# Attention on TensorE: a group's value products moved to directly ahead of the next group's transposes

## What was changed

On TensorE the value products of group g - 1 stand between the first fill and the transposes of group g; the last group's stand where they stood. On VectorE the scaling by the inverse sums becomes a function, called for group g - 1 behind the inversions and ahead of the copies of the transposed probabilities. On ScalarE the high part of group g - 1 moves from ahead of the early weight cast to behind the queries' copy.

```diff
--- before.py
+++ after.py
@@ -1120,6 +1120,9 @@
         for g in range(NG):
             first, second, third = FILL[g]
             fill(first)
+            if g:
+                weigh(g - 1, 0)
+                weigh(g - 1, 1)
             transposes(g, 0)
             transposes(g, 1)
             fill(second)
@@ -1128,8 +1131,8 @@
             sums_turned(g, 0)
             sums_turned(g, 1)
             fill(third)
-            weigh(g, 0)
-            weigh(g, 1)
+        weigh(NG - 1, 0)
+        weigh(NG - 1, 1)
         pe.wait_ge(scored, 2 * NG)
         project_out(1, range(0, 1), range(2, 4))
         project_out(1, range(1, 2), range(0, 1))
@@ -1212,11 +1215,11 @@
             first, second, third = FILL[g]
             exps(g, 0)
             exps(g, 1)
-            if g:
-                attended_high(g - 1)
             for u in CAST_EARLY.get(g, ()):
                 weight_high(nc, act, M, S, u)
             leave_all("Q", first)
+            if g:
+                attended_high(g - 1)
             for u in CAST_LATE.get(g, ()):
                 weight_high(nc, act, M, S, u)
             act.wait_ge(r_filled, 2 * g + 2)
@@ -1307,6 +1310,13 @@
             nc.vector.tensor_copy(pt[c][:, :, :].rearrange("p (b h) q -> p b (h q)", b=2),
                                   banks[:, S_BANK[2 * c]:S_BANK[2 * c] + 2, TOK:2 * TOK]).then_inc(pt_ready, 1)
 
+        def attended(g):
+            dve.wait_ge(pv_filled, 2 * g + 2)
+            dve.wait_ge(r_out, g + 1)
+            if g:
+                dve.wait_ge(a_low, g)
+            tt(att, banks[:, PV, 0:TOK], rT[:, :], ALU.mult).then_inc(att_ready, 1)
+
         def attended_low(g):
             dve.wait_ge(a_high, g + 1)
             stt(M.AL[:, g, :], att, bias(BV, g), M.AH[:, g, :].bitcast(F32), ALU.add, ALU.subtract).then_inc(a_low, 1)
@@ -1322,6 +1332,8 @@
                 leave_k(name)
             invert(g, 0)
             invert(g, 1)
+            if g:
+                attended(g - 1)
             probs(g, 0)
             probs(g, 1)
             if g:
@@ -1330,11 +1342,7 @@
                 dve.wait_ge(nb_ready, g + 2)
                 score(g + 1, 0)
                 score(g + 1, 1)
-            dve.wait_ge(pv_filled, 2 * g + 2)
-            dve.wait_ge(r_out, g + 1)
-            if g:
-                dve.wait_ge(a_low, g)
-            tt(att, banks[:, PV, 0:TOK], rT[:, :], ALU.mult).then_inc(att_ready, 1)
+        attended(NG - 1)
         attended_low(NG - 1)
         dve.wait_ge(lb_high, 1)
         tt(lbl[:, :], lb[:, :], lbh[:, :].bitcast(F32), ALU.subtract).then_inc(lb_low, 1)
```

## The program it belongs to

```python
h = h + attn(layernorm(h))
# attn:
qkv = einsum("bsd,od->bso", x, w_qkv) + b_qkv
scores = einsum("bqhd,bkhd->bhqk", q, k) * scale + alibi   # causal
attn = softmax(scores, axis=-1)
out = einsum("bhqk,bkhd->bqhd", attn, v)
y = einsum("bsd,od->bso", out, w_out) + b_out
...
```

## Baseline

| | before |
|---|---|
| time, median of 3 (lowest to highest) | 210.79 us (210.79 to 211.21) |
| profiled execution: time / span of the slowest core | 210.8 / 209.1 us |
| TensorE busy (matmul / weight load) | 180.6 / 155.2 us |
| VectorE, ScalarE, GpSimd busy | 133.5, 140.8, 148.1 us |
| chain that ended last: TensorE's share | 76% |
| mean granted TensorE clock, this core | 0.966 |

### Its profile

How to read it: one execution, slowest core, us unless ns; L and a number is a source line. 1 busy time by engine, 2 the same in 40 slices (tenths; PEclk the granted TensorE clock), 3 DMA queues, 4 the chain that set the end, 5 groups by cost and what they waited for, 6 DMA issues and landing times.

```text
span 209.1 us, 4087 instructions; the slowest of 8 cores (208.0 to 209.1 us)
## 1 busy us (share of the span) xinstructions
PE 180.6 (86%) x1451; PEld 155.2 (74%) x1451; DVE 133.5 (64%) x401; ACT 140.8 (67%) x343; POOL 148.1 (71%) x127
## 2 busy tenths in 40 slices
PE   0095029976999999999999999999999999999995
PEld 0041025965998889997999998998877788888894
DVE  3999989877388790143456677787964463872511
ACT  6999987999787452736888599689769308630000
POOL 4000899999999999992749979998997954850000
PEclk9999856999799999999999999999999999999999
DMA  6980500000396033900399941820792014000202
GB/s 124 299 296 2 177 24 0 3 0 5 99 277 229 0 84 134 364 25 0 100 259 318 329 205 25 281 103 2 229 300 83 3 25 176 2 3 0 100 3 100
DMA packets 4628, 25.02 MB, mean 120 GB/s; under 512 B 640, under 2 KB 1024, under 8 KB 2048
## 3 DMA queue, kind: packets, MB, share of 16 engines
q1 hardware_dynamic: 4608, 24.76, 36.7%
HBM read 23.71 MB, written 1.05 MB: 118 GB/s over the span
## 4 chain that ended last, share of the span: by engine, by line
PE 76%; DVE 13%; ACT 6%; issue 2%; DMA 1%; DVEq 0%; ACTq 0%
PE banks L974 33%; PE banks L1038 11%; PE banks L1078 11%; PE banks L699 3%; PE banks L1002 3%; PE banks L993 3%; ACT h L607 2%; PE banks L1020 2%; PE banks L719 2%; PE banks L1059 2%; PE banks L1010 1%; PE banks L693 1%; PE banks L1095 1%; DVE banks L461 1%; DMA s_pack<-pack 1%
## 5 line engine op out<-in xcount | busy, mean ns | idle before, releaser
L179 POOL TENSOR_TENSOR w_low<-w_raw,w_high 128x512 fp32r<-128x512 f32 x72 | 97.4, 1392 | 13.7 <-ACT w_high L164 13.7
L164 ACT CAST w_high<-w_raw 128x2048 fp32r<-128x2048 f32 x20 | 37.7, 1897 | 0.6 <-DMA w_raw<-weights 0.6
L379 POOL TENSOR_TENSOR s_w<-s_g,s_e 128x512 f32<-128x512 f32 x16 | 21.9, 1390 | 17.9 <-DVE s_g L506 17.9
L974 PE MATMUL banks<-x_high,w_low 128*128 128x256 f32 x128 | 33.0, 294 | 0.0
L974 PE MATMUL banks<-x_high,w_high 128*128 128x256 f32 x128 | 31.4, 282 | 0.0
L1187 ACT ACTIVATE at_scores<-at_scores,at_minima 128x128 f32<-128x128 f32 x64 | 24.8, 389 | 5.9 <-DVE at_minima L1290 5.9
L719 PE MATMUL banks<-s_w,s_v 128*64 128x64 f32 x256 | 16.3, 288 | 10.9 <-DVE s_v L515 10.9
L974 PEld LDWEIGHTS banks<-x_high,w_low 128*128 128x128 f32 x128 | 24.3, 190 | 1.4 <-issue 1.2
L719 PEld LDWEIGHTS banks<-s_w,s_v 128*64 128x64 f32 x256 | 15.5, 211 | 13.1 <-issue 11.8
L974 PEld LDWEIGHTS banks<-x_high,w_high 128*128 128x128 f32 x128 | 24.4, 191 | 0.1
L974 PE MATMUL banks<-x_low,w_high 128*128 128x256 f32 x128 | 17.9, 282 | 0.0
(11 more groups left out here) (206 smaller groups left out, 415.7 us busy)
## 6 DMA issues: line engine op xcount, KB each, us to landing
w_raw<-weights SPq DMA_DIRECT2D x20, 1024.0 KB, 8.4
out<-ff_result SPq DMA_DIRECT2D x3, 256.0 KB, 2.1
ff_lora_a_gate<-la_gate SPq DMA_DIRECT2D x1, 544.0 KB, 8.2
at_out_b<-out_b SPq DMA_DIRECT2D x1, 512.0 KB, 4.1
ff_base_b<-base_b SPq DMA_DIRECT2D x1, 512.0 KB, 5.1
ff_lora_b<-lora_bt SPq DMA_DIRECT2D x1, 512.0 KB, 8.9
s_pack<-pack SPq DMA_DIRECT2D x1, 448.0 KB, 4.9
out<-ff_result SPq DMA_DIRECT2D x2, 128.0 KB, 1.8
```

Source lines behind the costliest of these rows:

```text
L164: nc.scalar.copy(M.high[k][:, :], M.raw[k][:, :]).then_inc(S.w_high, 1)
L179: ins = nc.gpsimd.tensor_tensor(out=M.low[k][:, piece], in0=M.raw[k][:, piece], in1=M.high[k][:, piece].bitcast(F32), op=ALU.subtract)
L379: ins = ptt(out=w[:, r, :, :, :], in0=spread(G[:, :, chunk(k)].rearrange("p c s -> p s c"), 3, NA), in1=spread(E[:, :, chunk(k)].rearrange ...
L974: ins = nc.tensor.matmul(*operands, start=(m == 0), stop=(m == ALL3 - 1))
```

## Timing with the edit

New time over old: 0.9984, so close to no change.

| | before | changed |
|---|---|---|
| time, median of 22 runs each (lowest to highest) | 211.09 us (210.58 to 212.08) | 210.68 us (210.31 to 211.21) |
| ratio, 95% interval | | 0.9984 (0.9977 to 0.9992) |
| TensorE busy (matmul / weight load) | 180.6 / 155.2 us | 180.2 / 154.8 us |
| first transposes to the end of the last value products | 67.36 us | 67.08 us |

What follows compares the result with a forecast made beforehand. TensorE was taken to bound the attention stretch. From 210.8 us, less 0.5 us for the seams of seven groups, the forecast was 210.3 us, 8 times in 10 between 209.2 and 211.1 us.

Steps and rivals of the forecast that it cites:

- TensorE bounds the stretch: Attention stretch, 88 to 172 us: the chain of waits is TensorE's own instructions, so only issue order and seams matter.
- the fourth step: VectorE and ScalarE should absorb the new order; VectorE's 0.43 us scaling runs during transposes, with 0.96 us idle before scores.
- The seam behind the value products: On TensorE, from narrow value products to projections: 24 projections take 3.06 us instead of 2.84, some 0.2 us.
- The seam becomes one from value products to transposes: On TensorE in seven of eight groups: worth 1.4 us if transposes start without the seam, nothing if it moves along.
- its likeness to the one from the scores to the turned sums: TensorE's narrow scores run into wide transposes of the sums with 0.12 us between weight loads, taken as nearest likeness.
- the 0.08 us: What each group keeps on TensorE by the scores' likeness, 0.5 us over seven groups.
- VectorE and ScalarE absorb the new order: VectorE's 0.43 us scaling runs while TensorE transposes, with 0.96 us idle later; ScalarE's high part is wanted after the copies.
- The way to slower: ScalarE's high part, behind a cast waiting for weights, comes late: 0.25 us in each of seven groups, giving 212.5 us.
- The largest chance, 0.46: Chance given to faster by over 0.2%; within 0.2% had 0.37, slower 0.17.

## Review

### Why the prediction was right, and which term was mis-sized

The main cause of the measured outcome, 210.68 against 211.09 us (ratio 0.9984, 0.9977 to 0.9992), is that the seam behind the narrow value products was moved and not removed. (A seam is the time by which a block on TensorE becomes longer because of the block ahead of it; the chain of waits is the chain of work that ended last.) Per group the projections gained 0.18 us (4.48 to 4.30) and the transposes, now behind the narrow block, lost 0.15 us (0.87 to 1.02). That leaves 0.03 us in each of the five middle groups; with 0.07 us in the last moved block and 0.01 in the first it makes 0.24 of the 0.28 us from the first transposes to the end of the last value products (67.36 to 67.08). With TensorE alone put back in its old order, the other engines in the new one, the same stretch took 67.35 us again. All eight cores show it: 67.32 to 67.36 us before, 67.06 to 67.08 changed, 67.33 to 67.37 with TensorE put back.

- *TensorE bounds the stretch, so its issue order and its seams alone can move the end.* It held for this change: the chain of waits in that stretch consists of TensorE's instructions alone, but for 0.04 us before and 0.03 us after. It holds only while the other engines keep up, as the fourth step shows.
- *The seam behind the value products costs some 0.2 us.* It held, with 0.18 us. With each group's value products split into two blocks, the same instructions in all, the projections behind a block took 1.62 us for 12 instead of 1.43, and the run took 213.98 us beside 212.18 us for the kernel before on the same chip, 0.8% more (0.5 to 1.1%).
- *The seam becomes one from value products to transposes, and by its likeness to the one from the scores to the turned sums (0.12 us) a group keeps 0.08 us, 0.5 us in all.* The direction was right; the 0.08 us was the mis-sized term. A middle group kept 0.03 us, the whole stretch 0.28 us: the seam given up was 0.18 instead of 0.20 us, the seam taken on 0.15 instead of 0.12. The likeness was read from the idle time of the weight loads, and that is not the price: behind the value products it is 0.20 us both ahead of projections, which were 0.18 us longer there, and ahead of transposes, which are 0.15 us longer there. In the chain of waits before the change two turned sums behind the scores take 0.37 us, while eight transposes in the midst of wide work take 0.87, or 0.11 each: 0.37 - 0.22 = 0.15 us, which is what the moved transposes paid. By that row a group would keep 0.20 - 0.15 = 0.05 us, 0.35 us over seven. It is no clean measure either: in the last group, where no scores stand ahead, two turned sums took 0.41 us behind a wait of 0.04 us. Why the transposes pay less than the projections stays open.
- *VectorE and ScalarE absorb the new order.* It held, with 0.83 us of VectorE's 0.96 us of idle time ahead of the next scores left (read in one middle group). For ScalarE it held because of the place that the change gave to the high part: with the high part put back ahead of the weight cast the kernel took 217.01 us, in one run, beside 212.18 us before on the same chip. The queries then came late, and TensorE waited for them.
- *The way to slower, a cast that waits for its weights and delays the high part.* It did not come about: in none of the seven moved groups did the low part wait for the high part (the one such wait, 0.5 us in the last group, was there before the change too).

That the forecast gain of 0.5 us came so near to the measured 0.34 us is in part luck. The term behind it was more than twice what a middle group kept, and the sum set out from 210.8 us, a median of three runs, where 22 runs gave 211.09. The largest chance, 0.46, stood on a gain of over 0.2%; it was 0.16%.

The Trainium skill, TensorEngine Tiling (Array Packing), section Tiling Modes, states that a change of the tiling mode drains TensorE, and that moving to another tile does not. The traces fit that: 0.20 us of idle weight load stand behind the 128x32 block whether projections or transposes follow, and one block more per group cost 0.33 us (2.33 us over seven groups), the products being the same. They do not show the drain by itself, and no run here separates it from another reason for the stop.

The measured 0.34 us and the chain's 0.28 us agree within the interval of 0.17 to 0.49. The time of the run with TensorE's old order (ratio 0.9993, 0.9975 to 1.001) is too wide to tell 0.16% from nothing; the cause rests on the chain of waits, on all eight cores, not on that time.

### What to carry to other kernels

Price a seam by how much longer the block behind it becomes in the chain of waits, not by the idle time of the weight loads ahead of it: here 0.20 us of idle time stood for 0.18 us in one place and 0.15 us in another. Moving a narrow block from one wide neighbour to another gains only the difference of two seams, here 0.03 us a group. To gain a whole seam there has to be one narrow block fewer; a kernel with fewer was not run, one block more cost 0.33 us a group. When a producer moves later, look at what stands behind its consumer on an in-order engine: with ScalarE's high part, which waits for the scaled value products, ahead of a 1.9 us cast and the next group's queries, the kernel took 217.01 us beside 212.18.

### What the runs showed of the hardware that was not expected

A block of narrow 128x32 products has a fixed price apart from its products: in the chain 8 took 0.36 us and 16 took 0.57. If each product costs the same, that is 0.026 us a product and 0.15 us for the block, with another 0.15 to 0.19 us on the wide block behind it.

VectorE's copy of the inverse sums, 128x128 within SBUF, took from 0.23 us to 1.3 us in the same kernel. In the changed kernel two of them ran while GpSimd stood idle for 3.50 us, ahead of its run from 107.43 us; the one of 1.16 us from 115.14 us lies inside that run. First VectorE, then GpSimd, with the one instruction of that run in which the long copy began:

```profile
104.75 0.23 DVE L1304 COPY _inverse_sums_by_feature<-at_inverse_sums 128x128 f32<-128x128 f32 x1
...
105.80 0.23 DVE L1304 COPY _inverse_sums_by_feature<-at_inverse_sums 128x128 f32<-128x128 f32 x1
```

```profile
107.43 10.04 POOL L179 TENSOR_TENSOR w_low<-w_raw,w_high 128x512 fp32r<-128x512 f32 x8 [3.50 <-ACT w_high L164]
...
114.94 1.28 POOL L179 TENSOR_TENSOR w_low<-w_raw,w_high 128x512 fp32r<-128x512 f32 x1
```

That copy ended at 116.30 us, 0.08 us behind the end of this GpSimd instruction. It is so for every long copy: over all eight cores of the changed kernel's profiled execution 82 of the 128 copies took over 0.3 us, and each of them ended 0.08 to 0.09 us behind the end of the GpSimd subtraction that ran when it began. The other 46 took 0.23 us; for 30 of them GpSimd stood idle, and 16 began in the last 0.10 to 0.15 us of a GpSimd instruction. In the kernel before, all 91 long copies too ended 0.08 to 0.09 us behind the end of a GpSimd instruction. So a long copy lasts until GpSimd's instruction is done. The long copy delayed the scaling behind it, but stayed inside VectorE's idle time. The Trainium skill, SBUF — State Buffer, section "SBUF: two separate sides", states that VectorE's two-port operations and GpSimd take a shared port pair in turn, for a whole instruction. The ends of the copies agree with that; no run here took GpSimd's work away, and that it is this port pair on which the copy waits no trace shows by itself.
